# The drive of a selective state scan formed by TensorE from diagonal matrices and read from PSUM, with carry copies on GpSimd

## The edit

B is no longer spread over the partitions. Per half TensorE transposes B, VectorE multiplies an identity with it into 8 x 16 diagonal matrices of 128 x 128, and per tile TensorE transposes delta x (8 blocks), which ScalarE copies from PSUM to SBUF. The drive of a step is 8 matmuls of 128 columns, one per block of 128 time steps, whose weights are the transposed delta x and whose moving operand is a diagonal of B; it lands in two PSUM banks in float32, and the scan reads it there. Two such pairs of banks exist; delta has one bank instead of two. The copy of the last state goes from VectorE to GpSimd, the join of a tile is issued after the second product of the next tile, and ScalarE's decays run on across the border of tiles. In the first half the scan starts from the constant 0.

```diff
-        pb = [EE(nc.psum_tensor(f"pb{i}", [128, 512], F32)) for i in range(7)]
+        pall = EE(nc.psum_tensor("pall", [128, 7 * 512], F32))
+        pb = [pall[:, i * 512:(i + 1) * 512] for i in range(7)]
         ptrb = EE(nc.psum_tensor("ptrb", [128, 1024], BF16))
...
-        Brep = arb(0, 8192)
+        diagB = arb(0, 8192).rearrange("p (a n j) -> p a n j", n=16, j=128)
         Crep = arb(8192, 8192)
         xfl = xblk.rearrange("p c b -> p (c b)")
         AbarB = [arf(17408, 1024), arf(18432, 1024)]
-        bbufB = [arb(19968, 512), arb(20480, 512)]
+        dxTB = [arb(19968, 512), arb(20480, 512)]
         hbufB = [arb(20992, 512), arb(23040, 512)]
         zbufB = [arb(21504, 512), arb(22016, 512)]
         deltaB2 = [arf(16384, 1024), xfl[:, 0:1024]]
         x1t2B = [arb(22528, 512), xfl[:, 1024:1536].bitcast(BF16)]
         dxbB = [arb(19456, 512), xfl[:, 1536:2048].bitcast(BF16)]
         yraw = xfl[:, 2048:2560].bitcast(BF16)
+        BT = xfl[:, 2560:2624].bitcast(BF16).rearrange("p (a n) -> p a n", n=16)
+        pbB = [pall[:, 1024:2048], pall[:, 2048:3072]]
...
-                e.wait_ge(S["a_e1"], 2 * m)
+            def delta_mm(m, b2):
+                e.wait_ge(S["a_e1"], 2 * m + b2)
                 off = (m // 16) * HT
-                for b2 in range(2):
-                    mm = e.matmul(out=pb[4 + b2][:, :], lhsT=wd2_sb[:, m % 16, :],
-                                  rhs=dbc[0:64, off + b2 * 512:off + (b2 + 1) * 512],
-                                  start=True, stop=True)
-                mm.then_inc(S["t_dt"], 1)
+                e.matmul(out=pb[6][:, :], lhsT=wd2_sb[:, m % 16, :],
+                         rhs=dbc[0:64, off + b2 * 512:off + (b2 + 1) * 512],
+                         start=True, stop=True).then_inc(S["t_dt"], 1)
+            def dx_t(m):
+                e.wait_ge(S["v_dx"], m + 1)
+                e.wait_ge(S["a_dxt"], m)
+                for tb in range(8):
+                    tr = e.transpose(out=ptrb[:, tb * 128:(tb + 1) * 128],
+                                     in_=dxbB[m % 2][:, tb * 128:(tb + 1) * 128],
+                                     identity=idn_sb[:, :])
+                tr.then_inc(S["t_dxt"], 1)
+            def drive(m, n):
+                k = 16 * m + n
+                if k >= 2:
+                    e.wait_ge(S["v_scan"], k - 1)
+                if n == 0:
+                    e.wait_ge(S["a_dxt"], m + 1)
+                for tb in range(8):
+                    mm = e.matmul(out=pbB[n % 2][:, tb * 128:(tb + 1) * 128],
+                                  lhsT=dxTB[m % 2][:, tb * 128:(tb + 1) * 128],
+                                  rhs=diagB[:, tb, n, :], start=True, stop=True)
+                mm.then_inc(S["t_b"], 1)
 
             for half in range(2):
-                for r in range(64):
-                    n, si, b2 = r // 4, (r // 2) % 2, r % 2
+                if half:
+                    e.wait_ge(S["v_y"], 16)
+                for tb in range(8):
+                    off = half * HT + tb * 128
+                    tr = e.transpose(out=ptrb[:, tb * 16:(tb + 1) * 16],
+                                     in_=bmt[:, off:off + 128], identity=idn_sb[0:16, 0:16])
+                tr.then_inc(S["t_bt"], 1)
+                for r in range(32):
+                    n, b2 = r // 2, r % 2
                     off = half * HT + b2 * 512
-                    src = (bmt, cmt)[si]
                     if half or r >= 2:
-                        e.wait_ge(S["a_rep"], 64 * half + r - 1)
+                        e.wait_ge(S["a_rep"], 32 * half + r - 1)
                     e.matmul(out=pb[2 + b2][:, :], lhsT=selr_sb[:, n, :],
-                             rhs=src[:, off:off + 512], start=True,
+                             rhs=cmt[:, off:off + 512], start=True,
                              stop=True).then_inc(S["t_rep"], 1)
-                delta_mm(16 * half)
+                delta_mm(16 * half, 0)
+                delta_mm(16 * half, 1)
+                e.wait_ge(S["a_bt"], half + 1)
+                dx_t(16 * half)
+                e.wait_ge(S["v_dg"], 8 * (half + 1))
+                e.wait_ge(S["a_rep"], 32 * (half + 1))
+                drive(16 * half, 0)
+                drive(16 * half, 1)
                 for ET in range(16):
                     m = 16 * half + ET
                     for n in range(16):
                         k = 16 * m + n
+                        if n < 14:
+                            drive(m, n + 2)
+                        elif ET < 15:
+                            drive(m + 1, n - 14)
                         e.wait_ge(S["v_z"], k + 1)
                         if n == 0:
                             e.wait_ge(S["v_y"], m)
@@ -745,23 +786,33 @@
                                           rhs=zbufB[n % 2][:, b2 * 512:(b2 + 1) * 512],
                                           start=n == 0, stop=n == 15)
                         mm.then_inc(S["t_y"], 1)
-                        if n == 2 and ET < 15:
-                            delta_mm(m + 1)
+                        if ET < 15:
+                            if n in (1, 6):
+                                delta_mm(m + 1, n // 6)
+                            elif n == 12:
+                                dx_t(m + 1)
 
...
+            def dx_t(m):
+                e.wait_ge(S["t_dxt"], m + 1)
+                if m >= 2:
+                    e.wait_ge(S["t_b"], 16 * (m - 1))
+                e.copy(out=dxTB[m % 2][:, :], in_=ptrb[:, :]).then_inc(S["a_dxt"], 1)
...
-                    n, si, b2 = r // 4, (r // 2) % 2, r % 2
-                    dst = (Brep, Crep)[si]
+                e.wait_ge(S["t_bt"], half + 1)
+                e.copy(out=BT.rearrange("p a n -> p (a n)"),
+                       in_=ptrb[:, 0:128]).then_inc(S["a_bt"], 1)
+                for r in range(32):
+                    n, b2 = r // 2, r % 2
                     off = n * 1024 + b2 * 512
-                    e.wait_ge(S["t_rep"], 64 * half + r + 1)
-                    e.copy(out=dst[:, off:off + 512], in_=pb[2 + b2][:, :]).then_inc(S["a_rep"], 1)
-                delta(16 * half)
+                    e.wait_ge(S["t_rep"], 32 * half + r + 1)
+                    e.copy(out=Crep[:, off:off + 512], in_=pb[2 + b2][:, :]).then_inc(S["a_rep"], 1)
+                delta(16 * half, 0)
+                delta(16 * half, 1)
+                dx_t(16 * half)
                 for ET in range(16):
                     m = 16 * half + ET
-                    decay(m, 0)
-                    decay(m, 1)
+                    if ET == 0:
+                        decay(m, 0)
+                        decay(m, 1)
                     for n in range(16):
-                        if n + 2 < 16:
+                        if n < 14:
                             decay(m, n + 2)
-                        if n == 5 and ET < 15:
-                            delta(m + 1)
+                        elif ET < 15:
+                            decay(m + 1, n - 14)
+                        if ET < 15:
+                            if n in (5, 7):
+                                delta(m + 1, n // 7)
+                            elif n == 12:
+                                dx_t(m + 1)
 
...
-            def drive(m, n):
-                k = 16 * m + n
-                if k >= 2:
-                    e.wait_ge(S["v_scan"], k - 1)
-                e.wait_ge(S["v_dx"], m + 1)
-                e.tensor_tensor(out=bbufB[n % 2][:, :], in0=dxbB[m % 2][:, :],
-                                in1=Brep[:, n * 1024:(n + 1) * 1024],
-                                op=ALU.mult).then_inc(S["v_b"], 1)
+            def join(m):
+                e.wait_ge(S["t_y"], 16 * (m + 1))
+                e.wait_ge(S["d_yg"], 16 * m)
+                for b2 in range(2):
+                    last = e.scalar_tensor_tensor(
+                        out=yraw[:, b2 * 512:(b2 + 1) * 512],
+                        in0=x1t2B[m % 2][:, b2 * 512:(b2 + 1) * 512],
+                        scalar=vecs[:, 32 + m % 16:33 + m % 16], in1=pb[b2][:, :],
+                        op0=ALU.mult, op1=ALU.add)
+                last.then_inc(S["v_y"], 1)
 
             for half in range(2):
-                e.wait_ge(S["a_rep"], 64 * (half + 1))
-                own.fence()
+                e.wait_ge(S["a_bt"], half + 1)
+                for tb in range(8):
+                    e.tensor_tensor(out=diagB[:, tb, :, :],
+                                    in0=idn_sb[:, :].unsqueeze(1).broadcast_to((128, 16, 128)),
+                                    in1=BT[:, tb, :].unsqueeze(2).broadcast_to((128, 16, 128)),
+                                    op=ALU.mult).then_inc(S["v_dg"], 1)
                 dx(16 * half)
                 for ET in range(16):
                     m = 16 * half + ET
-                    drive(m, 0)
-                    drive(m, 1)
                     for n in range(16):
                         k = 16 * m + n
```

(105 more changed lines are left out.)

## The program it belongs to

```python
x = silu(causal_conv(rmsnorm(resid) @ in_w.T))
A = -exp(A_log)
delta = softplus(x @ wd1.T @ wd2.T + wd2_b)
Bm = x @ wb.T                                  # (T, 16)
Cm = x @ wc.T                                  # (T, 16)
def step(h, (xt, dt, bt, ct)):                 # over t
    h = exp(dt[..., None] * A) * h + (dt * xt)[..., None] * bt[:, None, :]
    y = einsum('ben,bn->be', h, ct)
    return h, y
y = scan(step) + x * W_D
return resid + (y * silu(skip)) @ out_w.T
```

## Where the time went without the edit

| what | value |
| --- | --- |
| time, median of 3 runs | 6076.82 us (6059.13 to 6119.82) |
| profiled execution: its time | 6088.33 us |
| profiled execution: span of the slowest core | 6086.7 us |
| VectorE busy | 2987.8 us, 49% of the span |
| TensorE busy | 2688.4 us, 44% |
| ScalarE busy | 1469.6 us, 24% |
| GpSimd busy | 12.5 us, 18 instructions |
| chain that ended last | VectorE 38%, TensorE 27%, DMA 15%; L822 alone 19% |
| busy from 1500 to 2000 us (in the scan) | VectorE 467.73 us, TensorE 133.10 us, ScalarE 157.87 us, granted clock 0.50 |
| busy from 2500 to 3000 us (in the scan) | VectorE 467.05 us, TensorE 134.61 us, ScalarE 161.64 us, granted clock 0.50 |

### Its profile

One profiled execution on the slowest core, in us unless ns is written; L12 is line 12 of the kernel. 1 busy time (PEld: TensorE's weight loads), 2 busy tenths in 40 slices (PEclk: granted clock), 3 DMA queues, 4 the chain that ended last, 5 costly groups with the idle time before them and its releaser, 6 DMA issues.

```text
span 6086.7 us, 38212 instructions; the slowest of 8 cores (6006.2 to 6086.7 us)
## 1 busy us (share of the span) xinstructions
PE 2688.4 (44%) x9858; PEld 989.7 (16%) x9858; DVE 2987.8 (49%) x3720; ACT 1469.6 (24%) x2194; POOL 12.5 (0%) x18
## 2 busy tenths in 40 slices
PE   1197563573222222322222258372552577761362
PEld 0042211220000000000000023131220334430121
DVE  0300113457999998699999801312343133331332
ACT  1010020134333333433333211101111344440120
POOL 0000000000000000000000000000000000000000
PEclk9597655675555555555555579696775667765676
DMA  6303212210000000000000052326104200006313
GB/s 172 133 6 111 97 55 90 83 39 4 11 7 7 11 7 11 4 11 7 7 11 7 9 123 83 124 83 166 56 28 133 47 15 15 15 15 218 86 45 135
DMA packets 187800, 347.76 MB, mean 57 GB/s; under 512 B 29013, under 2 KB 38229, under 8 KB 186822
## 3 DMA queue, kind: packets, MB, share of 16 engines
q1 hardware_dynamic: 172950, 311.12, 14.7%
q0 software_dynamic: 14640, 34.21, 3.3%
HBM read 274.32 MB, written 104.86 MB: 62 GB/s over the span
## 4 chain that ended last, share of the span: by engine, by line
DVE 38%; PE 27%; DMA 15%; issue 9%; ACT 4%; POOLq 2%; DVEq 2%; SPq 1%; ACTq 0%; POOL 0%
DVE arena L822 19%; DMA xblk<-scr_x 6%; DVE arena L831 5%; PE pb L571 4%; DMA scr_x<-xblk 2%; PE pb L621 2%; POOLq L197 2%; PE pb L956 2%; PE pb L889 2%; PE pb L1087 2%; PE pb L529 2%; PE pb L879 2%; PE pb L975 2%; PE pb L966 2%; DVE arena L436 1%
## 5 line engine op out<-in xcount | busy, mean ns | idle before, releaser
L822 DVE TENSOR_TENSOR_SCAN arena<-arena,hcar 128x1024 bf16<-128x1024 f32 x512 | 1200.0, 2344 | 0.0
L744 PE MATMUL pb<-arena,idn_sb 128*128 128x512 bf16 x1024 | 517.8, 608 | 1508.7 <-DVE arena L831 1508.7
L771 ACT ACTIVATE arena<-xblk,Aneg 128x1024 f32<-128x1024 f32 x256 | 294.0, 1148 | 697.4 <-DVE arena L822 697.4
L771 ACT ACTIVATE arena<-arena,Aneg 128x1024 f32<-128x1024 f32 x256 | 293.8, 1148 | 679.5 <-DVE arena L822 679.3
L744 PEld LDWEIGHTS pb<-arena,idn_sb 128*128 128x128 bf16 x1024 | 70.1, 104 | 1956.4 <-issue 1956.4
L831 DVE TENSOR_TENSOR arena<-arena 128x1024 bf16<-128x1024 bf16 x512 | 350.8, 685 | 11.4 <-DVE arena L822 11.4
L571 PE MATMUL pb<-xnbf,arena 128*128 128x512 bf16 x1024 | 264.7, 428 | 128.3 <-DMA arena<-scr_M 76.6
L1228 DVE TENSOR_REDUCE vecs<-pb 128x1 f32<-128x128 f32 x256 | 74.7, 292 | 412.6 <-PE pb L1140 353.9
L956 PE MATMUL pb<-arena 128*128 128x512 bf16 x512 | 128.6, 418 | 322.8 <-DVE arena L1032 241.6
L347 ACT ACTIVATE arena<-xblk 128x4096 bf16<-128x4096 f32 x24 | 86.8, 3617 | 693.7 <-DMA xblk<-scr_x 693.7
L368 PE MATMUL pb<-arena,ones_b 128*1 128x512 bf16 x192 | 84.2, 617 | 379.3 <-ACT arena L347 379.3
(11 more groups left out here) (176 smaller groups left out, 3900.1 us busy)
## 6 DMA issues: line engine op xcount, KB each, us to landing
xblk<-scr_x SPq DMA_DIRECT2D x64, 2048.0 KB, 8.0
scr_x<-xblk SPq DMA_DIRECT2D x24, 2048.0 KB, 6.8
arena<-scr_x SPq DMA_DIRECT2D x8, 2048.0 KB, 21.9
scr_x<-arena SPq DMA_DIRECT2D x8, 2048.0 KB, 15.2
xblk<-x_in SPq DMA_DIRECT2D x4, 2048.0 KB, 10.5
arena<-scr_M SPq DMA_DIRECT2D x4, 2048.0 KB, 12.5
scr_x<-arena SPq DMA_DIRECT2D x16, 512.0 KB, 2.6
scr_yg<-xblk SPq DMA_DIRECT2D x32, 256.0 KB, 2.0
```

The costliest lines, as they stand in the source:

```text
L744: mm = e.matmul(out=pb[b2][:, :], lhsT=idn_sb[:, :], rhs=zbufB[n % 2][:, b2 * 512:(b2 + 1) * 512], start=n == 0, stop=n == 15)
L771: e.activation(out=AbarB[n % 2][:, :], in_=deltaB2[m % 2][:, :], func=AF.Exp, scale=Aneg[:, m % 16, n:n + 1]).then_inc(S["a_ex"], 1)
L822: e.tensor_tensor_scan(out=hbufB[n % 2][:, :], data0=AbarB[n % 2][:, :], data1=bbufB[n % 2][:, :], initial=hcar[:, ET, n:n + 1], op0=ALU.mult,
```

## On the chip

Faster: a run takes 6.7% less time than it did.

| | before | after |
| --- | --- | --- |
| time, median | 6067.98 us (4 runs, 6036.39 to 6119.82) | 5656.49 us (4 runs, 5639.83 to 5714.44) |
| ratio | | 0.9331, 95% interval 0.9236 to 0.9426 |
| scan stage, core 0: first matmul to start of last join | 2147.6 us (1345.9 to 3493.5) | 1729.1 us (1275.3 to 3004.4) |
| granted clock of TensorE in the steps | 0.50 | 0.55 to 0.59 |

The kernel became faster by about 411 us (by the interval, 348 to 464 us); 5700 had been predicted. Whole times of one program differ by over 1% between executions, but the scan stage has the same length on all cores within 1 us (after: 1729.1 on core 0, 1729.6 on core 3). So the reasons are read from the stage, which lost 418.5 us: the whole gain, within the interval.

The account below looks back on a forecast made before the run. VectorE was taken to set the pace of the scan stage. Savings of 312 + 18 + 39 + 24 = 393 us gave 5684 us; with 15 us added for stalls, 5700 us was predicted, range 5640 to 5800.

Parts of the forecast that it names:

- VectorE sets the pace: Scan stage: a step lasts 3.79 us on VectorE; removing 512 drives at 0.61 us of pitch gives 312 us.
- What is added on TensorE has room: Scan steps: drive and sum take TensorE 2.85 us if no weight load is hidden, under the new 3.1 us step.
- Transposes of a tile and the late join disturb little: Tile borders: transposes push TensorE past one step, which the second buffer should mostly take up; the join no longer waits.
- The 15 us set aside for stalls: 15 us added for stalls at tile borders and GpSimd's copies meeting VectorE, priced by no row.
- The join's wait: End of a tile: the join no longer waits there, giving back nearly all of 42 us, say 39.
- The carry copy: Scan steps: 256 carry copies at about 0.07 us leave VectorE, 18 us.
- the preparation of the halves: Ahead of the halves: ScalarE makes half of 128 copies, 34 us less; new work takes back about 5 us per half.
- The way to a slower kernel: TensorE: unpipelined 128-column matmuls make a drive 3.2 us, a step 4.2 us, about 6285 us; slower by over 1%: chance 0.02.

## Looking back

### Why the prediction was right, and where its sizes were off

The main cause of the gain is that the drive, the product of delta x with a row of B, left VectorE, the engine whose chain of scan and product sets the length of every step. With the drive alone put back on VectorE the scan stage is 346.5 us longer, of 418.5 us that the whole change took from it (2147.6 to 1729.1 us): 307 us are the products in the steps at 0.60 us each, 39.5 us the longer preparation of the two halves. The rest of the change, left in place in that run, kept 72 us.

- **VectorE sets the pace, so its removed pitch is the gain.** Predicted 512 x 0.61 = 312 us; measured 307 us. It was right to count the pitch (0.61 us from start to start) and not the duration (0.69 us), which would have given 353 us.
- **What is added on TensorE has room.** Predicted: 2.85 us of matmuls in a step of 3.1 us if no weight load is hidden. Measured: 1.01 us for the eight matmuls of a drive, weight loads hidden, and 1.9 us from its start to the end of the sum over states. Only 2 of 512 scans waited for a drive, and with every drive made twice the stage grew by 3.0 us. Where two drives stand behind each other, ahead of a half, 16 matmuls took 1.86 us at a granted clock of 0.50, 0.85 us more than eight (core 0, line below). The Trainium skill (TensorE: Matmul & The Clock Gate, section Back-to-back issue gap) gives a gap of N / 1.2 ns at the low clock, 107 ns for 128 columns, so eight would be issued in 0.85 us, an estimate from its figure; the trace agrees, with the same 0.85 us.

```profile
1307.08 1.86 PE L744 MATMUL pall<-arena 128*128 128x128 bf16 x16 [1.25 <-ACT arena L815]
```

- **Transposes of a tile and the late join disturb little.** The join, VectorE's sum of a tile's result with x W_D, now comes after the second product of the next tile. TensorE stood 130.8 us waiting for joins, and none of it reached a scan. The 15 us set aside for stalls were not needed.
- **The join's wait.** Predicted 39 us; putting the join back at the tile's end cost 41.9 us.
- **The carry copy.** For the copy of the last state, moved to GpSimd, 18 us were predicted; putting it back on VectorE cost 14.3 us. GpSimd's 256 copies (0.19 us each) did not slow VectorE.
- **The step that was mis-sized: the preparation of the halves.** The prediction took the busy time of 64 copies on ScalarE, 34 us, less 10 us for new work, 24 us in all. From the kernel before to the kernel after the preparation of both halves fell from 103.0 to 66.3 us, by 36.7 us (with the drive alone put back it was 105.8 us, longer than before the change, hence the 39.5 us above). In the kernel before two such copies take 1.07 us, but pairs of them start 1.41 us apart, because ScalarE also waits 0.33 us for a matmul; 64 copies are 45 us by this pitch. The new work, with the transposes, their copy and the first drives, then took back about 8 us in both halves, so the 10 us were sized nearly right. VectorE built the diagonals of a half beside the copies and still waited 9.6 and 8.3 us for delta afterwards, so they cost nothing. The timeline before, core 0:

```profile
1380.46 1.07 ACT L782 CAST arena<-pb 128x512 bf16<-128x512 f32 x2 [0.33 <-PE pb L732]
...
1381.87 1.07 ACT L782 CAST arena<-pb 128x512 bf16<-128x512 f32 x2 [0.33 <-PE pb L732]
```

- **The term that was missing: the constant start.** In the first half the scan starts from the constant 0 and no longer from a column in SBUF; it fell from 2344 to 2278 ns. Undoing that alone cost 15.5 us.

The prediction summed 393 us, less 15 us set aside for stalls, 378 us; the stage lost 418.5 us. The preparation (12.7 us more than predicted), the constant start (15.5 us) and the unused 15 us add up to 43 us; the drive, the join and the carry copy together are off by 6 us the other way. That makes 37 us of the 40.5 us between the two, and about 3 us stay open. The whole times, with an interval of 58 us to either side, could not have told these terms apart. The way to a slower kernel, matmuls of 128 columns at 0.4 us each that don't pipeline, did not come about: a drive took 1.01 us, not 3.2 us.

### What to carry to other kernels

Where one engine's chain sets the length of every step, price each piece moved off it by its pitch from start to start: the drive's product was worth 0.60 us, not its 0.69 us, and the carry copy 0.06 us, not its 0.15 us. The same holds for preparation that alternates between two engines, where the busy time of one (34 us) was below the pitch of the pair (45 us). An engine that is idle for more than half of a step can take a product as matmuls with diagonal matrices, as here, where the double buffer lets it start a whole step ahead; a single buffer was not tried.

### What the runs showed of the hardware

- A scan over 1024 columns took 2278 to 2281 ns when it started from a constant and 2340 to 2344 ns when it started from a column in SBUF, whether the drive came as bf16 from SBUF or as float32 from two PSUM banks. A float32 drive in PSUM cost the scan nothing against a bf16 drive in SBUF. The Trainium skill (VectorE: DVE Perf Modes, section The perf-mode tier table) has a product of two tensors run at the lowest of its rates once an operand lies in PSUM; the scan is not in that table, and here it showed no such step.
- TensorE's granted clock was the higher, the more it had to do: 0.50, which is 1.2 GHz, with only the sum over states, 0.55 to 0.59 in the mean with the drives, 0.90 to 0.95 with every drive made twice. In a step of that last run at the full clock (1.00, 2.4 GHz) two matmuls of 512 columns took 0.59 us in place of 1.01 us, and 16 of 128 columns 1.05 us. So TensorE was busy for 244 of 450 us there, where half as many drive matmuls had kept it busy for 256.
